# Group norm's inverse root in a recurrent layer: a power on GpSimd instead of shift and Newton rounds on VectorE

## The chip, the cores and the metric

The kernel runs on one core of one Trainium2 chip. The metric is the device time of one execution in microseconds; for the kernel before it is the median of three runs. The engines are called as in the profile: PE is TensorE's matmul, PEld its weight load, DVE is VectorE, ACT is ScalarE, POOL is GpSimd, SP is SyncE, which issues the DMAs.

## What is computed

Four layers in a row over x of shape (8, 256, 512) in float32: a recurrent layer (RWKV time mixing and a feed-forward part), a latent cross-attention layer, a second recurrent layer, and a small cross-attention layer. The change is inside the recurrent layer, in the norm over each head of 16 values that follows the recurrence:

```python
_, out = jax.lax.scan(step, s0, rkvw)          # 256 tokens, 32 heads of 16 x 16 state
og = out.reshape(b, l, h, s_)                  # s_ = 16
m = og.mean(-1, keepdims=True)
va = ((og - m) ** 2).mean(-1, keepdims=True)
og = ((og - m) / jnp.sqrt(va + 1e-05)).reshape(b, l, e) * gn_w + gn_b
x1 = x + og * g @ Wo.T
xc = _ln(x1, ln2_w, ln2_b)                     # then the feed-forward part
```

The second recurrent layer is the same with `rsqrt(var + EPS)`. Where the tokens lie on partitions there are 128 partitions x 2 token tiles x 32 heads, so the inverse root is taken of a tile of 128x64.

## The kernel before

`rwkv_layer` is called twice. It works through the 8 batch elements as a software pipeline: step t does the recurrence of element t, the group norm, output product and second layer norm of element t-1 (`st.mid`), the end of the feed-forward part of element t-2, and the projections of element t+1. `pipeline` makes the steps -2 to 1, then 2 to 5 in a hardware loop, then 6, 7 and 8. Steps 1 to 8 each hold one group norm, so there are 16 in the program. Steps 2 to 6 have the full order, step 7 uses the tables `..._LAST`, and step 8 the lists `..._END`.

Within a step each engine goes through 16 groups of the recurrence (NG = 16). After its work for group g it does the jobs that a table gives for slot g: `PE_SLOTS`, `ACT_SLOTS`, `DVE_SLOTS`, `POOL_SLOTS` (L63 to L69). The order is fixed by hand; engines wait for each other with semaphores.

For each group, GpSimd copies the start state and multiplies the loaded v by k (L643, L647; three groups ahead, `LEAD`), VectorE runs two scans (L825), then either VectorE (L830) or, for groups 3, 4, 8, 9, 13 and 15 (`R_ON_POOL`), GpSimd (L661) multiplies by r, and TensorE sums over the state with four small matmuls (L455), two groups behind VectorE (`LAG`).

The jobs around the change: C_OT centres the recurrence's output with a matmul (L400) into a PSUM buffer; ScalarE squares it (L521); under the name V_ROOT VectorE sums the squares of each head (L729, into `hvar`), scales and adds epsilon (L732, `hve`) and takes the inverse root (`inverse_root`, L706 to L721, into `hrs`); under the name C_OT VectorE multiplies the centred values by it (L773), which signals `gn_scaled`. C_GNT transposes the result (L404, through L351), and C_WO is the output product. D_FR, D_FK and D_FV are the products of the feed-forward part of the element before (L366 and L358). A_XV is a matmul on TensorE (L375), then a product on VectorE (L805) and an addition on GpSimd (L636). Two PSUM buffers are shared by all these jobs (`BUFFER`, L40): A_XV's matmul uses buffer 0, as C_OT did, and so waits for `gn_scaled`. In step 7 the matmul after it that waits for `gn_scaled` is C_GNT, and in step 8 too.

The two layer norms take their inverse roots on GpSimd, with a power of 2 columns (L621 to L626).

Of the kernel before, what the change touches and what calls it, by code (L numbers as in the profile page):

```python
# [8 lines left out]
I32 = mybir.dt.int32  # L9
ALU = mybir.AluOpType  # L10
# [9 lines left out]
S = 16  # L20
# [4 lines left out]
EPS = 1e-5  # L25
# [38 lines left out]
            [D_FV, A_XR, A_PD1, C_WO], [], [A_PD2], [A_PR, A_XG], [F_XT, A_CF], [], [F_W1]]  # L64
ACT_SLOTS = [[], [G_PG, D_XT], [A_PK, C_OT], [D_FR], [], [D_FK], [], [A_PV, C_GNT], [], [], [A_PD1], [A_PD2],
             [A_PR, V_NORM2], [V_LN1], [F_XT], [F_W1]]
DVE_SLOTS = [[A_XK], [G_PG, D_XT], [], [V_ROOT, C_OT], [A_XV], [], [A_XW], [], [C_GNT], [D_FV, A_XR],
             [V_LN1, C_WO, V_LN2], [], [], [A_PR, A_XG], [F_XT], [A_CF]]
POOL_SLOTS = [[A_XK], [], [], [], [A_XV], [], [A_XW], [], [], [], [A_XR, V_LN2], [V_LN1], [], [A_XG], [], []]  # L69
PE_LAST = [[G_PG], [D_XT], [C_OT], [], [D_FR], [C_GNT], [C_WO, D_FK], [], [], [D_FV], [E_XT], [], [E_FK], [E_FR],  # L70
           [], []]
ACT_LAST = [[], [G_PG, D_XT], [C_OT], [], [D_FR], [C_GNT], [], [], [D_FK, V_NORM2], [], [], [E_XT], [], [E_FK],
            [E_FR], []]
DVE_LAST = [[], [G_PG], [D_XT], [V_ROOT, C_OT], [], [], [C_GNT], [], [C_WO], [V_LN2], [D_FV], [], [E_XT], [], [], []]
POOL_LAST = [[], [], [], [], [], [], [], [], [V_LN2], [], [], [], [], [], [], []]
PE_END = list(END_JOBS)
ACT_END = [C_OT, C_GNT, V_NORM2, E_XT, E_FK, E_FR]
DVE_END = [V_ROOT, C_OT, D_FV, C_GNT, C_WO, V_LN2, E_XT, E_FV]
POOL_END = [V_LN2]
R_ON_POOL = (3, 4, 8, 9, 13, 15)  # L80
LAG = 2
READ_AFTER = 2
# [2 lines left out]

RING = 8
LEAD = 3
NEWTON = 3
ROOT_STEPS = 2 + 3 * NEWTON


def up_to(n, per, k):

    return n * per + k
# [7 lines left out]
def wait_apart(eng, s, sem, value):  # L102


    if not (isinstance(value, int) and value <= 0):
        eng.wait_ge(sem, value)
        eng.nop().then_inc(s["parted"], 1)
# [73 lines left out]
def rwkv_layer(nc, layer, k, sems, w, x_src, x_dst, v_rows):  # L181
# [3 lines left out]
    with ExitStack() as ctx:  # L185
# [34 lines left out]
        small = sb("small", [P, 336])  # L220
# [5 lines left out]
        hvar = small[:, 64:128]  # L226
        hve = small[:, 128:192]
        hrs = small[:, 192:256]
        nhalf = k["nhalf"]

        def cm(x):
            return x[:, :].rearrange("p (c t) -> p c t", c=NC)
# [9 lines left out]
        s = sems  # L242
# [11 lines left out]
        with nc.Block() as block:  # L254
# [79 lines left out]

            @block.tensor
            def _(pe):
                pe.wait_ge(s["zeros"], up_to(layer, 5, 5))

                def free(st, j):

# [137 lines left out]
            @block.scalar  # L478
            def _(act):
                act.wait_ge(s["weights"], up_to(layer, 16 * 2, 16 * 2))  # L480
                act.wait_ge(s["zeros"], up_to(layer, 5, 5))
                act.wait_ge(s["ready"], up_to(layer, 14, 14))

                def normalise(st, n, which, x, out):
# [120 lines left out]
            @block.gpsimd  # L605
            def _(pool):
                pool.memset(decay[0][:, :, 0:1], 0.0).then_inc(s["zeros"], 1)
                pool.memset(decay[1][:, :, 0:1], 0.0).then_inc(s["zeros"], 1)
                pool.memset(th[:, :, :], 0.0).then_inc(s["zeros"], 1)
                pool.wait_ge(s["zeros"], up_to(layer, 5, 3))  # L610
                for half in range(2):
                    row = DD * half + DM
                    pool.memset(th[row:row + 1, 0:5, :], 1.0).then_inc(s["zeros"], 1)
                pool.wait_ge(s["zeros"], up_to(layer, 5, 5))

                def inverse_root(which, n):

                    _, mv, vare, rstd, shift = norms[which]
                    sem = s["rstd" + which]
                    wait_apart(pool, s, s["moments" + which], up_to(n, 2, 2))  # L620
                    pool.tensor_scalar(vare, mv[:, :, 1], 1.0, EPS, ALU.mult, ALU.add).then_inc(sem, 1)  # L621
                    pool.tensor_scalar(shift, mv[:, :, 0], -1.0, None, ALU.mult).then_inc(sem, 1)
                    wait_apart(pool, s, sem, up_to(n, 4, 1))
                    pool.tensor_tensor(rstd, vare, nhalf[:, :], ALU.pow).then_inc(sem, 1)
                    wait_apart(pool, s, sem, up_to(n, 4, 3))
                    pool.tensor_tensor(shift, shift, rstd, ALU.mult).then_inc(sem, 1)  # L626

                def dense(st, j):
                    if j == V_LN2 and st.mid:
                        inverse_root("2", st.n(1))  # L630
                    elif j == V_LN1 and st.first:
                        inverse_root("1", st.n(-2))
                    elif j in TURN and st.ahead:
                        pool.wait_ge(s["shift_mixed"], up_to(st.n(-1), 5, TURN[j] + 1))
                        m = cm(mixed_in(st, TURN[j]))
                        pool.tensor_tensor(m, m, ext[:, :, 1:T + 1], ALU.add).then_inc(s["mixed"], 1)  # L636

                def drive(batch, n, parity, g):

                    c, jg = g // 4, g % 4  # L640
                    kv = ring[g % RING]
                    pool.wait_ge(s[f"v_ring{g % RING}"], up_to(n, 16 * (NG // RING), 16 * (g // RING + 1)))
                    pool.tensor_copy(kv[:, :, 0:1], s0[:, bass.ds(batch, 1), c, jg:S:4].rearrange("p a j -> p j a"))\  # L643
                        .then_inc(s["s0_in"], 1)
                    if g == 0:
                        pool.wait_ge(s["k"], up_to(n, 1, 1))
                    pool.tensor_tensor(kv[:, :, 1:T], kv[:, :, 1:T],  # L647
                                       kT[parity][:, c:c + 1, 0:T - 1].broadcast_to([P, 4, T - 1]),
                                       ALU.mult).then_inc(s["kv"], 1)

                def drive_ahead(st, g):
                    if g + LEAD < NG:
                        if st.wkv:
                            drive(st.t, st.n(0), st.parity, g + LEAD)
                    elif st.ahead:
                        drive(st.t + 1, st.n(-1), 1 - st.parity, g + LEAD - NG)

                def scale_by_r(st, g):
                    if st.wkv and g in R_ON_POOL:
                        pool.wait_ge(s["scanned"], up_to(st.n(0), 2 * NG, 2 * g + 2))  # L660
                        pool.tensor_tensor(ring[g % RING][:, :, :], ring[g % RING][:, :, :],  # L661
                                           rT[st.parity][:, g // 4:g // 4 + 1, :].broadcast_to([P, 4, T]),
                                           ALU.mult).then_inc(s["rs_pool"], 1)

                def body(st):
                    for g in range(NG):
                        drive_ahead(st, g)
                        for j in slots(st, g, POOL_SLOTS, POOL_LAST, POOL_END):
                            dense(st, j)
                        scale_by_r(st, g)  # L670

                pipeline(pool, layer, body)

            @block.vector
            def _(dve):
# [27 lines left out]
                        wait_apart(dve, s, s["stats" + which], up_to(n, 2, tt + 1))  # L703
                        dve.bn_aggr(mv[:, tt, :], stats[:, tt, :]).then_inc(s["moments" + which], 1)

                def inverse_root(sem, n, x, half, y):  # L706

                    done = [0]

                    def then(m):  # L710
                        m.then_inc(sem, 1)
                        done[0] += 1

                        dve.wait_ge(sem, up_to(n, ROOT_STEPS, done[0]))

                    then(dve.tensor_scalar(half.bitcast(I32), x.bitcast(I32), 1, None, ALU.logical_shift_right))
                    then(dve.tensor_scalar(y.bitcast(I32), half.bitcast(I32), -1, 0x5F3759DF, ALU.mult, ALU.add))
                    for _ in range(NEWTON):
                        then(dve.scalar_tensor_tensor(out=half, in0=y, scalar=-0.5, in1=y, op0=ALU.mult, op1=ALU.mult))
                        then(dve.tensor_tensor(half, half, x, ALU.mult))  # L720
                        then(dve.scalar_tensor_tensor(out=y, in0=half, scalar=1.5, in1=y, op0=ALU.add, op1=ALU.mult))  # L721

                def dense(st, j):
                    q = st.parity
                    if j == V_ROOT:
                        if st.mid:
                            n = st.n(1)
                            dve.wait_ge(s["squared"], up_to(n, 1, 1))
                            dve.tensor_reduce(hvar, c0[:, :].rearrange("p (h j) -> p h j", j=S), AX, ALU.add)\  # L729
                               .then_inc(s["hvar"], 1)  # L730
                            dve.wait_ge(s["hvar"], up_to(n, 1, 1))
                            dve.tensor_scalar(hve, hvar, 1.0 / S, EPS, ALU.mult, ALU.add).then_inc(s["hve"], 1)  # L732
                            dve.wait_ge(s["hve"], up_to(n, 1, 1))
                            inverse_root(s["hrs"], n, hve, hvar, hrs)
                        return
                    if j == V_LN2:
                        if st.mid:
# [29 lines left out]
                        dve.scalar_tensor_tensor(out=x[:, :, :], in0=dt_[:, :, :], scalar=0.5, in1=x[:, :, :],  # L767
                                                 op0=ALU.mult, op1=ALU.add).then_inc(s["x_new"], 1)
                    elif j == C_OT:
                        dve.wait_ge(s["hrs"], up_to(n, ROOT_STEPS, ROOT_STEPS))  # L770
                        if in_step(st.first_t, D_XT):
                            dve.wait_ge(s["dense"], st.job(D_XT))
                        dve.tensor_tensor(c1[:, :].rearrange("p (h j) -> p h j", j=S),  # L773
# [1040 lines left out]
```

## Time and profile before

| | |
|---|---|
| median of 3 runs | 3374.78 us (3372.32 to 3378.61) |
| the profiled execution | 3381.02 us, its span 3379.2 us |
| PE busy | 2897.1 us (86%) |
| DVE busy | 1726.5 us (51%) |
| ACT busy | 928.0 us (27%) |
| POOL busy | 1118.3 us (33%) |
| mean granted TensorE clock | 0.926 of full speed |

All times in rows are microseconds from the start of the span unless marked ns. In a timeline a row is a run of equal instructions: start, length, engine, line, operation, what it writes and reads, and in brackets how long the engine was idle before it and what ended that.

### The profile page before, as it was taken

The page shows a single profiled execution, that of the slowest core. Times are in us where ns is not written, and L with a number is a line of the kernel's source. Part 1 is how long each engine was busy: PE and PEld are TensorE (multiplying, and loading weights), DVE is VectorE, ACT ScalarE, POOL GpSimd, SP SyncE. Part 2 cuts the span into 40 slices and gives each one's busy share as a digit, 9 for nine tenths or more (in the row PEclk, how much of TensorE's full clock was granted, in tenths as well). Part 3 has the DMA queues.
Part 4 walks back from the last instruction along what each step waited for, and adds up shares of the span by engine and source line. Part 5 has one row for each costly group of instructions (what it writes and reads, how often), then busy time and mean ns, then how long its engine had stood idle before and what let it go on. Part 6 is the DMA issues. An engine that isn't in the chain of part 4 may idle for free. (4 is left out here: it accounts for less than half of the span.)

```text
span 3379.2 us, 37829 instructions
## 1 busy us (share of the span) xinstructions
PE 2897.1 (86%) x13616; PEld 1826.1 (54%) x13616; DVE 1726.5 (51%) x2534; ACT 928.0 (27%) x1771; POOL 1118.3 (33%) x879
## 2 busy tenths in 40 slices
PE   5778888987779999999999998676889888876888
PEld 3445555554445665666666665354555555533555
DVE  1777878778514324333243332157787777772111
ACT  2223232232214424234242332122322233221111
POOL 2766566566200000000000000056665656640000
PEclk9888899988879999999999999788899889987999
DMA  4443333333150000000000000334333333322011
GB/s 151 117 111 101 103 100 101 89 101 105 37 192 9 12 16 7 15 15 7 21 7 15 9 1 7 133 89 117 101 100 94 104 97 98 102 60 86 33 56 50
DMA packets 92084, 233.87 MB, mean 69 GB/s; under 512 B 8176, under 2 KB 18928, under 8 KB 91392
## 3 DMA queue, kind: packets, MB, share of 16 engines
q1 hardware_dynamic: 91904, 231.46, 24.1%
q8 instruction: 113, 1.85, 0.2%
q14 instruction: 67, 0.55, 0.1%
HBM read 206.30 MB, written 25.14 MB: 68 GB/s over the span
## 5 line engine op out<-in xcount | busy, mean ns | idle before, releaser
L647 POOL TENSOR_TENSOR r_ring<-r_ring,r_kT 128x1020 f32<-128x1020 f32 x256 | 602.2, 2353 | 0.0
L825 DVE TENSOR_TENSOR_SCAN r_ring<-V,r_ring 128x512 f32<-128x512 f32 x512 | 595.5, 1205 | 4.6 <-issue 4.6
L661 POOL TENSOR_TENSOR r_ring<-r_ring,r_rT 128x1024 f32<-128x1024 f32 x96 | 226.2, 2356 | 215.4 <-DVE r_ring L825 215.4
L1320 POOL TENSOR_TENSOR l_xnew<-l_xtok,l_b 128x512 f32<-128x512 f32 x16 | 19.9, 1266 | 819.1 <-DMA x_after<-l_xnew 775.6
L1241 ACT ACTIVATE l_probs<-l_probs,l_small 128x512 f32<-128x512 f32 x256 | 182.6, 714 | 303.6 <-DVE l_small L1348 303.3
L1343 DVE CUSTOM_DVE_ANT_0 l_probs<-V,l_maskb 128x512 f32<-128x512 f32 x256 | 166.9, 689 | 188.7 <-PE V L1019 188.4
L636 POOL TENSOR_TENSOR r_m<-r_m,r_ext 128x1024 f32<-128x1024 f32 x80 | 173.7, 2171 | 257.7 <-DVE r_m L805 257.7
L1003 PE MATMUL D<-l_xnT,l_w 128*128 128x256 f32 x1024 | 238.9, 388 | 1.8 <-ACT l_xnT L1301 1.8
L455 PE MATMUL O<-r_ring,red 128*32 128x256 f32 x2048 | 171.5, 428 | 75.9 <-POOL r_ring L661 62.8
L1079 PE MATMUL D<-l_w,l_hidden 128*128 128x512 f32 x512 | 234.8, 604 | 0.0
L1003 PEld LDWEIGHTS D<-l_xnT,l_w 128*128 128x128 f32 x1024 | 191.8, 192 | 68.9 <-issue 39.3
L375 PE MATMUL D<-r_th,r_w 64*128 64x256 f32 x768 | 131.8, 470 | 96.8 <-DVE r_c L773 46.8
L830 DVE TENSOR_TENSOR r_ring<-r_ring,O 128x1024 f32<-128x1024 f32 x160 | 195.4, 1221 | 33.4 <-ACT O L590 28.4
L1079 PEld LDWEIGHTS D<-l_w,l_hidden 128*128 128x128 f32 x512 | 92.7, 189 | 137.7 <-issue 137.7
L375 PEld LDWEIGHTS D<-r_th,r_w 64*128 64x128 f32 x768 | 78.4, 219 | 154.7 <-issue 70.4
L358 PE MATMUL D<-r_e,r_wfk 128*128 128x256 f32 x512 | 137.4, 435 | 27.2 <-DVE r_e L753 27.2
L1030 PEld LDWEIGHTS D<-ident,l_probs 128*128 128x128 f32 x1024 | 118.9, 141 | 53.7 <-issue 41.9
L805 DVE TENSOR_TENSOR r_m<-D,r_sx 128x1024 f32<-128x1024 f32 x80 | 97.6, 1219 | 97.0 <-PE D L375 96.4
L1019 PE MATMUL V<-l_kT,l_qT 32*128 32x512 f32 x512 | 145.9, 639 | 1.0 <-ACT l_kT L1234 1.0
L358 PEld LDWEIGHTS D<-r_e,r_wfk 128*128 128x128 f32 x512 | 112.7, 223 | 56.5 <-issue 37.7
L358 PE MATMUL D<-r_m,r_wg 128*128 128x256 f32 x512 | 140.9, 443 | 1.4 <-DVE r_uv L817 1.4
L455 PEld LDWEIGHTS O<-r_ring,red 128*32 128x32 f32 x2048 | 48.3, 113 | 170.9 <-issue 68.4
(184 smaller groups left out, 4641.5 us busy)
## 6 DMA issues: line engine op xcount, KB each, us to landing
r_ring<-v_rows SPq DMA_DIRECT2D x256, 512.0 KB
x_after<-r_xr SPq DMA_DIRECT2D x16, 512.0 KB, 6.7
l_w<-in_l_w SPq DMA_DIRECT2D x2, 4096.0 KB, 26.1
v_rows<-r_vb SPq DMA_DIRECT2D x256, 31.9 KB
r_xin<-in_x SPq DMA_DIRECT2D x8, 512.0 KB, 7.4
r_xr<-in_x SPq DMA_DIRECT2D x8, 512.0 KB, 8.1
l_xtok<-x_after SPq DMA_DIRECT2D x8, 512.0 KB, 3.7
l_ctok<-in_ctx SPq DMA_DIRECT2D x8, 512.0 KB, 3.6
```

Source lines behind the costliest of these rows:

```text
L358: m = pe.matmul(dst[:, o, :], wt[:, c, o * P:(o + 1) * P], x[:, c, :], start=(c == 0), stop=(c == NC - 1))
L375: m = pe.matmul(dst[:, 2 * half + i, :], w2[rows, f, i * P:(i + 1) * P], th[rows, f, :], start=True, stop=True)
L455: m = pe.matmul(O[32 * q:32 * q + 32, :], red[:, jg, :], ring[g % RING][:, q, :], start=(jg == 0), stop=(jg == 3))
L636: pool.tensor_tensor(m, m, ext[:, :, 1:T + 1], ALU.add).then_inc(s["mixed"], 1)
L647: pool.tensor_tensor(kv[:, :, 1:T], kv[:, :, 1:T], kT[parity][:, c:c + 1, 0:T - 1].broadcast_to([P, 4, T - 1]), ALU.mult).then_inc(s["kv"], 1)
L661: pool.tensor_tensor(ring[g % RING][:, :, :], ring[g % RING][:, :, :], rT[st.parity][:, g // 4:g // 4 + 1, :].broadcast_to([P, 4, T]), ALU ...
L825: dve.tensor_tensor_scan(half, wrep[c % 2][:, :], half, 0.0, ALU.mult, ALU.add)\
L830: dve.tensor_tensor(ring[g % RING][:, :, :], ring[g % RING][:, :, :], r_now.unsqueeze(1).broadcast_to([P, 4, T]), ALU.mult).then_inc(s["rs ...
L1003: m = pe.matmul(dst, wt[:, c, o * P:(o + 1) * P], x[:, c, :], start=(c == 0), stop=(c == NC - 1))
L1079: x = pe.matmul(rows1[tt], hidden[:, c, tt * P:(tt + 1) * P], w2[:, c, :], start=(c == 0), stop=(c == NF - 1))
L1241: act.activation(p_[:, :], p_[:, :], ACT.Exp, bias=neg[:, 2 * tt + i:2 * tt + i + 1], scale=1.0 / DH, accum_out=total[:, tt * NH + h:tt * ...
L1343: dve.tensor_tensor_reduce(probs[tt][i][:, :], V[i][:, :], maskb[:, :], 1.0, MASKED, ALU.add, ALU.max, top[:, 2 * tt + i:2 * tt + i + 1])\
```

## The change

On VectorE, V_ROOT keeps only the sum of squares. The scaling moves to GpSimd, and the shift, the subtraction from a constant and the three Newton rounds are replaced there by one power with the exponent -0.5, held in a tile of 128x64 that is filled at the start of each layer. V_ROOT is entered in GpSimd's tables at slot 3, ahead of the product with r of group 3, in the full order, in step 7 and in step 8. VectorE's job C_OT moves from slot 3 to slot 4 in the full order (there ahead of A_XV) and in step 7; in step 8 it stays behind V_ROOT. It now waits for the power's semaphore count of 1.

```diff
-DVE_SLOTS = [[A_XK], [G_PG, D_XT], [], [V_ROOT, C_OT], [A_XV], [], [A_XW], [], [C_GNT], [D_FV, A_XR],
+DVE_SLOTS = [[A_XK], [G_PG, D_XT], [], [V_ROOT], [C_OT, A_XV], [], [A_XW], [], [C_GNT], [D_FV, A_XR],
-POOL_SLOTS = [[A_XK], [], [], [], [A_XV], [], [A_XW], [], [], [], [A_XR, V_LN2], [V_LN1], [], [A_XG], [], []]
+POOL_SLOTS = [[A_XK], [], [], [V_ROOT], [A_XV], [], [A_XW], [], [], [], [A_XR, V_LN2], [V_LN1], [], [A_XG], [], []]
-DVE_LAST = [[], [G_PG], [D_XT], [V_ROOT, C_OT], [], [], [C_GNT], [], [C_WO], [V_LN2], [D_FV], [], [E_XT], [], [], []]
-POOL_LAST = [[], [], [], [], [], [], [], [], [V_LN2], [], [], [], [], [], [], []]
+DVE_LAST = [[], [G_PG], [D_XT], [V_ROOT], [C_OT], [], [C_GNT], [], [C_WO], [V_LN2], [D_FV], [], [E_XT], [], [], []]
+POOL_LAST = [[], [], [], [V_ROOT], [], [], [], [], [V_LN2], [], [], [], [], [], [], []]
-POOL_END = [V_LN2]
+POOL_END = [V_ROOT, V_LN2]
-NEWTON = 3
-ROOT_STEPS = 2 + 3 * NEWTON
...
-        nhalf = k["nhalf"]
+        nhalf, hhalf = k["nhalf"], small[:, 256:320]
...
+                pool.memset(hhalf, -0.5).then_inc(s["zeros"], 1)
...
                 def dense(st, j):
-                    if j == V_LN2 and st.mid:
+                    if j == V_ROOT:
+                        if st.mid:
+                            n = st.n(1)
+                            wait_apart(pool, s, s["hvar"], up_to(n, 1, 1))
+                            pool.tensor_scalar(hve, hvar, 1.0 / S, EPS, ALU.mult, ALU.add).then_inc(s["hve"], 1)
+                            wait_apart(pool, s, s["hve"], up_to(n, 1, 1))
+                            pool.tensor_tensor(hrs, hve, hhalf, ALU.pow).then_inc(s["hrs"], 1)
+                    elif j == V_LN2 and st.mid:
                         inverse_root("2", st.n(1))
...
-                def inverse_root(sem, n, x, half, y):
...
-                    then(dve.tensor_scalar(half.bitcast(I32), x.bitcast(I32), 1, None, ALU.logical_shift_right))
-                    then(dve.tensor_scalar(y.bitcast(I32), half.bitcast(I32), -1, 0x5F3759DF, ALU.mult, ALU.add))
-                    for _ in range(NEWTON):
-                        then(dve.scalar_tensor_tensor(out=half, in0=y, scalar=-0.5, in1=y, op0=ALU.mult, op1=ALU.mult))
-                        then(dve.tensor_tensor(half, half, x, ALU.mult))
-                        then(dve.scalar_tensor_tensor(out=y, in0=half, scalar=1.5, in1=y, op0=ALU.add, op1=ALU.mult))
...
                             dve.tensor_reduce(hvar, c0[:, :].rearrange("p (h j) -> p h j", j=S), AX, ALU.add)\
                                .then_inc(s["hvar"], 1)
-                            dve.wait_ge(s["hvar"], up_to(n, 1, 1))
-                            dve.tensor_scalar(hve, hvar, 1.0 / S, EPS, ALU.mult, ALU.add).then_inc(s["hve"], 1)
-                            dve.wait_ge(s["hve"], up_to(n, 1, 1))
-                            inverse_root(s["hrs"], n, hve, hvar, hrs)
...
-                        dve.wait_ge(s["hrs"], up_to(n, ROOT_STEPS, ROOT_STEPS))
+                        dve.wait_ge(s["hrs"], up_to(n, 1, 1))
```

The rest of the diff counts one more fill in the semaphore `zeros` (6 in place of 5, and 4 in place of 3).

## Rows read from the trace of the kernel before

**Rows 1.** The page's first part: busy time, share of the span, instructions.
```profile
PE 2897.1 (86%) x13616; PEld 1826.1 (54%) x13616; DVE 1726.5 (51%) x2534; ACT 928.0 (27%) x1771; POOL 1118.3 (33%) x879
```

**Rows 2.** Busy time by stretch: one full step, then granted clock, DMA share, GB/s.
```profile
302.90:408.90 106.00, 92.24 (x458) 58.43 (x457) 81.37 (x96) 30.06 (x55) 66.45 (x52) 0.92 0.37 100
```

**Rows 3.** Timeline of VectorE around one inverse root of a full step.
```profile
616.85 1.20 DVE L729 TENSOR_REDUCE r_small<-r_c 128x64 f32<-128x1024 f32 x1
618.07 1.33 DVE L732 TENSOR_SCALAR r_small<-r_small 128x64 f32<-128x64 f32 x1
619.44 0.20 DVE L716 TENSOR_SCALAR r_small<-r_small 128x64 int32<-128x64 int32 x1
619.67 2.22 DVE L717 TENSOR_SCALAR r_small<-r_small 128x64 int32<-128x64 int32 x1
...
624.41 1.22 DVE L773 TENSOR_TENSOR r_c<-D,r_small 128x1024 f32<-128x1024 f32 x1 [0.19 <-DVE r_small L721]
625.56 2.33 DVE L825 TENSOR_TENSOR_SCAN r_ring<-V,r_ring 128x512 f32<-128x512 f32 x2
627.98 1.22 DVE L805 TENSOR_TENSOR r_m<-D,r_sx 128x1024 f32<-128x1024 f32 x1
```

**Rows 4.** Timeline of GpSimd in the same stretch.
```profile
617.01 2.35 POOL L661 TENSOR_TENSOR r_ring<-r_ring,r_rT 128x1024 f32<-128x1024 f32 x1 [12.47 <-DVE r_ring L825]
...
619.45 2.39 POOL L647 TENSOR_TENSOR r_ring<-r_ring,r_kT 128x1020 f32<-128x1020 f32 x1
```

**Rows 5.** Timeline of TensorE in the same step.
```profile
614.54 7.13 PE L366 MATMUL D<-r_wfr,r_e 128*128 128x512 f32 x16
621.61 0.64 PE L455 MATMUL O<-r_ring,red 128*32 128x256 f32 x8
625.77 2.08 PE L375 MATMUL D<-r_th,r_w 64*128 64x256 f32 x8 [3.52 <-DVE r_c L773]
...
628.79 8.46 PE L358 MATMUL D<-r_e,r_wfk 128*128 128x256 f32 x32
...
637.75 1.14 PE L375 MATMUL D<-r_th,r_w 64*128 64x256 f32 x8
...
639.38 7.17 PE L358 MATMUL D<-r_m,r_wv 128*128 128x256 f32 x32
```

**Rows 6.** Waits: engine, line waited for, us in total, times, longest.
```profile
PE D L375 <- DVE r_c L773: 46.8, 12, 5.7
```

**Rows 7.** Lines L732 and L716: shortest, median, longest ns, first and last start.
```profile
L732 DVE TENSOR_SCALAR r_small<-r_small x16: 195/1332/1342, 203.5 to 3047.2; 128x64 f32<-128x64 f32 x16
L716 DVE TENSOR_SCALAR r_small<-r_small x16: 194/1294/2399, 203.8 to 3047.4; 128x64 int32<-128x64 int32 x16
```

**Rows 8.** Lines L624 and L626 (the layer norms' power and product), idle before L626.
```profile
L624 POOL TENSOR_TENSOR r_small<-r_small,nhalf x32: 708/720/722, 15.8 to 3069.5; 128x2 f32<-128x2 f32 x32
...
L626 POOL TENSOR_TENSOR r_small<-r_small x32: 196/197/198, 16.7 to 3070.4; 128x2 f32<-128x2 f32 x32
...
  POOL r_small L624: 5.7, 32
```

**Rows 9.** Timelines at the roots of steps 1, 7 and 8.
```profile
202.29 1.22 DVE L729 TENSOR_REDUCE r_small<-r_c 128x64 f32<-128x1024 f32 x1 [4.36 <-ACT r_c L521]
...
207.01 1.22 DVE L773 TENSOR_TENSOR r_c<-D,r_small 128x1024 f32<-128x1024 f32 x1 [0.47 <-DVE r_small L721]
...
208.29 2.08 PE L375 MATMUL D<-r_th,r_w 64*128 64x256 f32 x8 [5.66 <-DVE r_c L773]
...
818.07 1.19 DVE L729 TENSOR_REDUCE r_small<-r_c 128x64 f32<-128x1024 f32 x1
...
826.91 1.07 PE L351 MATMUL D<-ident,r_c 128*128 128x128 f32 x8 [1.67 <-DVE r_c L773]
...
898.91 1.22 DVE L729 TENSOR_REDUCE r_small<-r_c 128x64 f32<-128x1024 f32 x1 [3.26 <-ACT r_c L521]
...
904.63 1.06 PE L351 MATMUL D<-ident,r_c 128*128 128x128 f32 x8
```

**Rows 10.** TensorE by stretch: length, busy (instructions), granted clock, DMA share, GB/s.
```profile
617.00:622.20 5.20, 5.20 (x19) 1.00 0.51 128
622.30:625.70 3.40, 0.00 (x0) 0.84 0.51 128
625.80:631.00 5.20, 5.20 (x21) 0.50 0.26 64
```

## What the change is predicted to do

> **What bounds the kernel now.** I read the page first. TensorE is busy 86% of the span, VectorE 51%, GpSimd 33% [rows 1], but these are averages over four layers, and the change touches only the two recurrent ones. So I cut one of those layers into its steps, from one group norm reduction to the next: a full step takes 106.0 us, with TensorE busy 92.2, VectorE 81.4, GpSimd 66.5 [rows 2]. TensorE is idle 14 us in each step, and every engine runs an order written by hand, so a delay on TensorE or VectorE passes down the line unless there is slack at that very place. I then followed one inverse root (the step that has its reduction at 616.85) on three engines, as a time relative to t0, the start of the reduction L729.
>
> VectorE [rows 3]: reduction until t0 + 1.2, the scaling L732 1.33, the shift L716 0.20, the subtraction L717 2.22, nine Newton operations in the 2.3 us from 621.89 to 624.22, then the group norm's scaling C_OT (L773) at t0 + 7.56 for 1.22, the two scans of group 4, and the shifted mix A_XV (L805) at t0 + 11.13. GpSimd [rows 4]: the product with r of group 3 from t0 + 0.16 for 2.35, the next product with k at t0 + 2.6 for 2.39, and then nothing until it gets A_XV's result. TensorE [rows 5]: the gate product D_FR until t0 + 4.8, a head reduction, then 3.52 us idle until C_OT ends, because A_XV writes to the PSUM buffer that C_OT reads. The table of waits has this one as 46.8 us in 12 places [rows 6]. So the root is on the path: at this point TensorE waits for it, VectorE is doing it, and GpSimd waits for what is behind it.
>
> **What is removed.** On VectorE the scaling, the shift, the subtraction and nine Newton operations go: from t0 + 1.2 to t0 + 7.56, 6.4 us. The three single-source operations are long only beside GpSimd: their shortest is 0.19, L732's median is 1.33, and L716's longest 2.40 [rows 7]. In the step shown L732 ends (619.40) about when GpSimd's 2.35 us operation ends (619.36), and L717 (621.89) with its 2.39 us one (621.84). That is 3.2 us of the 6.4. (The Trainium skill, page "SBUF — State Buffer", section "SBUF: two separate sides", tells of a port pair that VectorE and GpSimd hold in turn for a whole instruction; the trace agrees, with these 1.33 and 2.22 us. By the same rule the power would hold the pair for its whole length; the scans that run beside it take one of their two sources from PSUM [rows 3], so I add nothing for that.)
>
> **What is added.** GpSimd gets the scaling (128x64) and one power (128x64), between its product with k of group 6 and its product with r of group 3, and a wait for the reduction. The wait itself is nearly free: GpSimd waits for the scans of group 3 there today (12.47 us idle, ended 1.0 us before the reduction's end) [rows 4]. But behind it are now queued the product with r of group 3, wanted by TensorE's head reduction after A_XV, and the product with k of group 7. The scaling is small: VectorE does the same 64 columns in 0.19, and I take 0.2 and two hand-offs of 0.2 (the idle before L773 is 0.19 [rows 3], before L626 0.18 in each place, 5.7 us over 32 [rows 8]). So the power starts at t0 + 1.2 + 0.6, and C_OT can start at t0 + 2.0 + P, P being its length. The two extra small fills before the layers are under 1 us and beside weight loads.
>
> **The price P** is what all depends on, and no row has a power of 64 columns. The layer norms' power (L624) has 2 columns and takes 0.720 us; a multiplication of the same 2 columns (L626) takes 0.197 [rows 8]. A two-source product of 1020 columns takes 2.35 [rows 4], so 1018 more columns cost 2.16 us, 2.1 ns each, and the 0.197 is nearly all fixed. The power's own excess is 0.523 us. Two readings:
> (a) the excess repeats per column, 0.26 us each: P = 0.2 + 64 x 0.26 = 16.9 us. If even the fixed part repeated, 32 x 0.72 = 23 us.
> (b) the excess comes once: P = 0.72 + 62 x 0.0021 = 0.85 us.
> I take (a). GpSimd's plain arithmetic shows a fixed part of only 0.197. [...] The value is an estimate from a row 32 times smaller, and between (a) and (b) lies a routine that overlaps several columns: with four at a time, 0.2 + 16 x 0.52 = 8.6 us.
> (The Trainium skill, "GPSIMD Engine Reference", section "Elementwise — side-by-side cycle accounting", puts two-input work at about 2.6 cycles per element. Read as a rule for any operation it would give reading (b); this trace agrees with it for the 1020-column product, and no row here shows it for a power.)
>
> **What is moved.** C_OT goes behind the scans of group 4 (2.33 us) and directly ahead of A_XV. VectorE can do these scans while the power runs. But A_XV now has TensorE's A_XV between it and C_OT: in the trace A_XV starts 3.57 us after C_OT starts [rows 3], of which the scans fill 2.3 today; in the new order VectorE stands idle there. In step 8 C_OT stays right behind the root, with nothing between to cover the power.
>
> **The sum with P = 16.9.** C_OT starts at t0 + 18.9.
> Ten full steps (five in each layer): C_OT was at t0 + 7.6 to 7.8; TensorE's A_XV, VectorE's A_XV and what GpSimd does next all follow at the same distance as before, and GpSimd's delayed work (product of group 3 until t0 + 21.1, of group 7 until 23.6) is about done when A_XV arrives at 22.5. Each is later by 11.2: 112 us.
> Two first steps (t = 1, one per layer): t0 is 202.29, no gate product covers, and C_OT starts at t0 + 4.72, TensorE's A_XV at 208.29 [rows 9]. Later by 14.2: 28 us.
> Two steps before the last (t = 7): TensorE's transposes of C_GNT start at t0 + 8.84 (826.91 [rows 9], t0 being 818.07); they come 11.4 later, while VectorE has two scans less to do afterwards: about 10 each, 20 us.
> Two end steps: t0 = 898.91, TensorE's transposes at 904.63 [rows 9], behind a product that hides the root. They would start at t0 + 20.2 instead of t0 + 5.7: 14.5 each, 29 us.
> Sum: 112 + 28 + 20 + 29 = 189 us. Against the profiled execution's 3381.0 us that is 3570; the median of the runs is 6 us below that execution, so I forecast 3564.
> The gate on TensorE's clock is not in the sum. After the 3.5 us idle it is at 0.50 (1.2 GHz) for the next 5 us, where it was at 1.00 (2.4 GHz) before the idle [rows 10]; A_XV takes 2.08 instead of 1.14 us and the product behind it runs slowly too [rows 5]. This loss is there in both kernels if the idle stays, and could be 0 to 2 us more per step with 15 us of idle: up to 25 us.
>
> **Rivals.**
> Flat power (b), P = 0.85: C_OT is then held by the scans alone, at t0 + 3.6, and has ended before TensorE is free at t0 + 5.4. TensorE's 3.5 us idle closes, and if the clock stays up with it, up to 0.9 us of A_XV and 1.3 of the next product come back: 3.5 to 5.7, say 4.6, in ten steps, 1 in each first step, 4 in each t = 7, nothing in the end steps, hidden behind the product. 46 + 2 + 8 = 56 us: 3319. Not 6.4 a step, since TensorE's work D_FR is late next. For it: a product's 1018 further columns cost 2.1 ns each, so columns are cheap on GpSimd as a rule. Against it: the 0.52 us excess over a multiplication, with only two columns to spend it on. The full gain holds up to P = 2.2; the change breaks even in a full step at P = 5.6 (C_OT at the old t0 + 7.6), that is at 0.085 us per column.
> Partly overlapped power, P = 8.6: C_OT at t0 + 10.6, 3.0 later in ten steps, 5.9 in the first ones, 2 in t = 7, 6 in the end steps: 30 + 12 + 4 + 12 = 58 us, 3433. Nothing in the rows speaks for four columns at a time rather than one.
> No effect: the power's cost about 5 to 6 us, or later waits taking back what is won. TensorE's other idle times in the step (behind VectorE and ScalarE) move along with it, so I give this little.
>
> **How the numbers follow.** Per-column power 0.50, partly overlapped and slower 0.18, no effect 0.05, cheap power (flat or up to 5 us) 0.27. A difference of 0.2%, 7 us, is about what measurements of this kernel can tell. Faster 0.27, within it 0.05, slower 0.68. The per-column case has its own range of 3520 (a little overlap) to 3600 (with the clock). As the cheap case holds more than 2 in 10, the range over all reaches to it: 3312 to 3600.
>
> **What would show it.** The duration of the 128x64 power on GpSimd decides: near 17 us, near 9, or near 1. With 17: VectorE idle about 15 us before L773, that wait ended by GpSimd; TensorE idle before A_XV 3.5 + 11.2 = 15 us; step length 106 + 11 = 117 us. If the power is short: no single-source VectorE operation of 1.3 or 2.2 us left, TensorE's idle before A_XV gone, VectorE waiting about 1 to 3 us for A_XV. The forecast is wrong if the power is under 5.6 us, or if the delay in a step doesn't add up over the steps.

## The result and the profile after

| | before | after |
|---|---|---|
| median | 3373.55 us (4 runs, 3370.34 to 3378.61) | 3445.18 us (4 runs, 3442.89 to 3446.03) |
| ratio | | 1.021, 95% interval 1.0192 to 1.0228 |
| profiled execution | 3381.02 us | 3445.44 us, span 3443.7 us |

The changed kernel is slower, by 71.6 us in the medians and by 64.4 us between the two profiled executions. The forecast was 3564 us, the partly overlapped rival 3433 us, the range 3312 to 3600 us.

The page's first part, of the changed kernel:

```profile
PE 2888.9 (84%) x13616; PEld 1821.6 (53%) x13616; DVE 1645.6 (48%) x2342; ACT 927.8 (27%) x1771; POOL 1291.0 (37%) x913
```

Against [rows 1] VectorE lost 81 us of work and 192 instructions (12 for each of the 16 roots), and GpSimd gained 173 us. Nearly all of that is one line. The lines of the changed root on GpSimd (shortest, median, longest ns, first and last start):

```profile
L632 POOL TENSOR_SCALAR r_small<-r_small x16: 246/246/248, 206.9 to 3102.6; 128x64 f32<-128x64 f32 x16
L634 POOL TENSOR_TENSOR r_small<-r_small x16: 10547/10557/10559, 207.3 to 3103.1; 128x64 f32<-128x64 f32 x16
```

The power of 64 columns takes 10.56 us, where the prediction took 16.9. The scaling takes 0.25.

The timelines of VectorE, GpSimd and TensorE around one root of a full step (reduction at 416.22; before: [rows 3 to 5]):

```profile
416.22 1.19 DVE L718 TENSOR_REDUCE r_small<-r_c 128x64 f32<-128x1024 f32 x1
417.33 2.33 DVE L810 TENSOR_TENSOR_SCAN r_ring<-V,r_ring 128x512 f32<-128x512 f32 x2
428.71 1.23 DVE L758 TENSOR_TENSOR r_c<-D,r_small 128x1024 f32<-128x1024 f32 x1 [9.06 <-POOL r_small L634]
432.28 1.23 DVE L790 TENSOR_TENSOR r_m<-D,r_sx 128x1024 f32<-128x1024 f32 x1 [2.34 <-PE D L373]
```

```profile
417.60 0.25 POOL L632 TENSOR_SCALAR r_small<-r_small 128x64 f32<-128x64 f32 x1 [13.68 <-DVE r_small L718]
418.04 10.56 POOL L634 TENSOR_TENSOR r_small<-r_small 128x64 f32<-128x64 f32 x1 [0.18 <-POOL r_small L632]
428.56 2.35 POOL L667 TENSOR_TENSOR r_ring<-r_ring,r_rT 128x1024 f32<-128x1024 f32 x1
430.85 0.19 POOL L649 COPY r_ring<-s 128x4 f32 x1
430.99 2.35 POOL L653 TENSOR_TENSOR r_ring<-r_ring,r_kT 128x1020 f32<-128x1020 f32 x1
433.58 2.17 POOL L642 TENSOR_TENSOR r_m<-r_m,r_ext 128x1024 f32<-128x1024 f32 x1 [0.24 <-DVE r_m L790]
```

```profile
420.98 0.64 PE L453 MATMUL O<-r_ring,red 128*32 128x256 f32 x8
430.07 2.08 PE L373 MATMUL D<-r_th,r_w 64*128 64x256 f32 x8 [8.45 <-DVE r_c L758]
432.08 1.08 PE L453 MATMUL O<-r_ring,red 128*32 128x256 f32 x8
433.09 7.56 PE L356 MATMUL D<-r_e,r_wfk 128*128 128x256 f32 x32
```

C_OT starts at t0 + 12.5, which is the prediction's t0 + 2.0 + P with the true P. VectorE idles 9.06 us for it, TensorE 8.45 us where it idled 3.2 to 3.7, and VectorE then 2.34 us for TensorE's A_XV. The waits name both (us in total, times, longest; the last line is of the kernel before):

```profile
DVE r_c L758 <- POOL r_small L634: 149.5, 16, 11.2
PE D L373 <- DVE r_c L758: 111.3, 12, 13.4
PE O L453 <- POOL r_ring L667: 66.8, 28, 9.7
...
PE O L455 <- POOL r_ring L661: 62.8, 24, 5.6
```

The second answers to [rows 6], 46.8 us there: it more than doubled, while TensorE's waits for GpSimd's products with r hardly grew. Two full steps, by stretch (busy times, then granted clock, DMA share, GB/s):

```profile
307.12:416.22 109.10, 91.95 (x458) 57.98 (x457) 75.39 (x85) 30.05 (x55) 77.25 (x53) 0.92 0.37 97
416.22:526.12 109.90, 92.18 (x457) 58.05 (x456) 75.50 (x85) 30.05 (x55) 77.26 (x53) 0.89 0.36 97
```

A step grew from 106.0 us [rows 2] to 109 or 110, though C_OT and both A_XV come 4.7 to 4.9 us later. The clock gives back a part of the difference, as shown below. In step 7 the longest wait of TensorE was not C_OT but what is queued behind the power, the product with r of group 3; in step 8 it was C_OT:

```profile
855.60 1.08 PE L453 MATMUL O<-r_ring,red 128*32 128x256 f32 x8 [8.02 <-POOL r_ring L667]
...
937.36 1.94 PE L349 MATMUL D<-ident,r_c 128*128 128x128 f32 x8 [8.02 <-DVE r_c L758]
```

### The profile page after: what moved, and what is told of

Same layout as the page of the kernel before. It is cut to its first block and busy times, and to the rows that moved or that the text cites. A ratio compares the mean times of both kernels' runs of the same rounds, so it can differ in the third digit from the quotient of the medians.

```text
span 3443.7 us, 37603 instructions
## 1 busy us (share of the span) xinstructions
PE 2888.9 (84%) x13616; PEld 1821.6 (53%) x13616; DVE 1645.6 (48%) x2342; ACT 927.8 (27%) x1771; POOL 1291.0 (37%) x913
## 5 line engine op out<-in xcount | busy, mean ns | idle before, releaser
L634 POOL TENSOR_TENSOR r_small<-r_small 128x64 f32<-128x64 f32 x16 | 168.9, 10556 | 2.9 <-POOL r_small L632 2.9
L356 PE MATMUL D<-r_e,r_wfk 128*128 128x256 f32 x512 | 126.4, 409 | 27.2 <-DVE r_e L738 27.2
L356 PE MATMUL D<-r_m,r_wk 128*128 128x256 f32 x512 | 119.9, 394 | 23.6 <-DVE r_gT L793 16.4
```

What stands on the lines that cost most here:

```text
L356: m = pe.matmul(dst[:, o, :], wt[:, c, o * P:(o + 1) * P], x[:, c, :], start=(c == 0), stop=(c == NC - 1))
L634: pool.tensor_tensor(hrs, hve, hhalf, ALU.pow).then_inc(s["hrs"], 1)
```

## The experiments

In the first four the kernel before had a median of 3373.8 us on the same chip, in the other four 3369.8.

### A power of 32 columns, and one of 2

The other columns of the inverse root hold a constant, so neither kernel computes the whole norm. The diff, to the changed kernel, is the one for 32 columns; the other has `0:2` in place of `0:32`.

```diff
-                pool.memset(hhalf, -0.5).then_inc(s["zeros"], 1)
+                pool.memset(small[:, 192:320], -0.5).then_inc(s["zeros"], 1)
...
-                            pool.tensor_tensor(hrs, hve, hhalf, ALU.pow).then_inc(s["hrs"], 1)
+                            pool.tensor_tensor(hrs[:, 0:32], hve[:, 0:32], hhalf[:, 0:32], ALU.pow).then_inc(s["hrs"], 1)
```

> The changed kernel with a power of 32 columns; the other 32 columns of the inverse root are a constant, so half of the heads are not normalised. Theory A (the loss is the power's length on the path, and the length is 0.40 us + 0.159 us per column, drawn through the two lengths seen, 0.73 us at 2 columns and 10.56 at 64): the power takes 5.5 us, the group norm's scaling starts at t0 + 7.5 as in the kernel before, full steps come out even, the first and the end steps are 3 us later each, the sum is +5 to +15 us over the kernel before (3380 to 3388). Rival B (the routine works in blocks and has a large fixed part): over 7 us for 32 columns, 20 us or more slower than before. Rival C (the loss is the new order, with C_OT behind two scans and GpSimd's product with r of group 3 behind the root): still 30 us or more slower than before at 5.5 us of power.

> The changed kernel with a power of 2 columns; the other 62 columns are a constant. This is the flat rival of the prediction made real. Theory A: the power takes 0.73 us, C_OT starts at t0 + 3.6 behind the scans of group 4, TensorE no longer idles before A_XV, 3.5 to 5.7 us per full step, 3319 us (3308 to 3335). Rival D (a step is bound elsewhere and what is gained at A_XV is lost at the next wait): within 15 us of the kernel before. Rival C (the order costs): slower than 3340.

With 32 columns: 3371.5 us, ratio 1.000 (0.9984 to 1.0016). With 2: 3282.2 us, ratio 0.9737 (0.9713 to 0.976). The power's line in each of the two kernels:

```profile
L634 POOL TENSOR_TENSOR r_small<-r_small x16: 5425/5436/5438, 201.7 to 3024.1; 128x32 f32<-128x32 f32 x16
```

```profile
L634 POOL TENSOR_TENSOR r_small<-r_small x16: 688/699/700, 206.5 to 2948.3; 128x2 f32<-128x2 f32 x16
```

From 2 to 32 columns each costs 0.158 us, from 32 to 64 0.160: a straight line with 0.38 us at its foot. So the price is in the main per column, as reading (a) had it; rival B falls. Rival C falls too: with 5.44 us of power the new order costs nothing. Theory A expected +5 to +15 us there, and the kernel came out 2 us under the one before, even within the interval. That is near the 5.6 us that the prediction gave as the break-even of a full step. TensorE's idle before A_XV is 3.0 to 3.7 us in the full steps, about as in the kernel before.

With 2 columns the gain was 92 us, where the prediction's flat rival had 56 and the expectation 3308 at the lowest. TensorE runs through without a gap, at a granted clock of 1.00 from 601.6 to 611.0 (timeline of a full step with its reduction at 596.85):

```profile
601.62 0.64 PE L453 MATMUL O<-r_ring,red 128*32 128x256 f32 x8
602.19 1.13 PE L373 MATMUL D<-r_th,r_w 64*128 64x256 f32 x8
603.25 0.64 PE L453 MATMUL O<-r_ring,red 128*32 128x256 f32 x8
603.82 7.17 PE L356 MATMUL D<-r_e,r_wfk 128*128 128x256 f32 x32
```

and eight of the ten full steps take 97 to 99.5 us, 5.6 to 8.9 less than the same steps of the kernel before (the other two, each ahead of a step 7, are shorter in both kernels). The prediction had worked out 3.5 to 5.7.

### The power made 16.9 us long

```diff
-        small = sb("small", [P, 336])
+        small = sb("small", [P, 384])
...
-                            wait_apart(pool, s, s["hve"], up_to(n, 1, 1))
+                            wait_apart(pool, s, s["hve"], up_to(n, 2, 1))
+                            pool.tensor_tensor(small[:, 336:372], hve[:, 0:36], hhalf[:, 0:36], ALU.pow).then_inc(s["hve"], 1)
+                            wait_apart(pool, s, s["hve"], up_to(n, 2, 2))
                             pool.tensor_tensor(hrs, hve, hhalf, ALU.pow).then_inc(s["hrs"], 1)
```

(a diff to the changed kernel)

> The changed kernel with one more power of 36 columns ahead, written to a place that nobody reads, so that GpSimd needs 10.56 + 0.2 + 6.1 = 16.9 us, the price on which the prediction's sum was made. It tests the sum apart from the price. If the sum was right: 189 us over the kernel before, 3563. If a late C_OT is partly made up for later, as the changed kernel's own time suggests (65 us where the sum's formula gives 84 with the true price): about 189 x 65/84 = 146, 3520. The further 6.3 us in each of 16 roots, one for one, would be 101 us over the changed kernel: 3546.

3550.5 us, ratio 1.0536 (1.0508 to 1.0564): 176.6 us over the kernel before, where the prediction's sum had 189, and 105 over the changed kernel, where one for one gives 101. The further power (6.13 us, again on the line: 0.38 + 36 x 0.16 = 6.14) moved C_OT to t0 + 18.8:

```profile
448.87 1.23 DVE L760 TENSOR_TENSOR r_c<-D,r_small 128x1024 f32<-128x1024 f32 x1 [15.37 <-POOL r_small L636]
```

```profile
450.23 2.08 PE L373 MATMUL D<-r_th,r_w 64*128 64x256 f32 x8 [14.76 <-DVE r_c L760]
...
453.25 7.54 PE L356 MATMUL D<-r_e,r_wfk 128*128 128x256 f32 x32
```

So the sum was good to 12 us at the price for which it was made; the reading by which a late C_OT is largely made up for later (146 us) falls. What failed was the price.

### The root left on VectorE, away from the shared port

```diff
-        hvar = small[:, 64:128]
-        hve = small[:, 128:192]
+        hvar, hve = (k["O"][1][:, o:o + 64] for o in (256, 320))
...
+                    if c == 1 and st.mid:
+                        act.wait_ge(s["hrs"], up_to(st.n(1), ROOT_STEPS, ROOT_STEPS))
...
-                        then(dve.scalar_tensor_tensor(out=half, in0=y, scalar=-0.5, in1=y, op0=ALU.mult, op1=ALU.mult))
-                        then(dve.tensor_tensor(half, half, x, ALU.mult))
+                        then(dve.scalar_tensor_tensor(out=half, in0=y, scalar=-0.5, in1=x, op0=ALU.mult, op1=ALU.mult))
+                        then(dve.tensor_tensor(half, half, y, ALU.mult))
```

(a diff to the kernel before)

> The kernel before, its root left on VectorE, with the sum of squares, its scaled form and the half in PSUM, so that none of the root's operations reads or writes two SBUF sides as before; each Newton round multiplies in another order (y by x first), and ScalarE's copy of r for group 4 waits for the root. Theory E (3.2 us of the 6.4 are GpSimd's hold on the shared port): no operation of the root over 0.35 us, C_OT starts at t0 + 4.4 to 5.4, TensorE's idle before A_XV falls from 3.6 to under 1 us, 30 to 45 us faster than before (3328 to 3343). Rival F (the 1.33 and 2.2 us come with the work itself or with the semaphores): unchanged, 3374, or slower by PSUM's longer access, 12 x 0.06 us in 16 roots, 12 us.

3300.9 us, ratio 0.9796 (0.977 to 0.9822): 73 us faster than the kernel before and 144 faster than the changed one, with the same computation (each Newton round multiplies in another order). VectorE around one root, then GpSimd in the same stretch:

```profile
400.45 1.20 DVE L730 TENSOR_REDUCE O<-r_c 128x64 f32<-128x1024 f32 x1
401.69 0.23 DVE L733 TENSOR_SCALAR O<-O 128x64 f32<-128x64 f32 x1
401.95 0.23 DVE L717 TENSOR_SCALAR O<-O 128x64 int32<-128x64 int32 x1
402.22 0.22 DVE L718 TENSOR_SCALAR r_small<-O 128x64 int32<-128x64 int32 x1
...
405.00 1.23 DVE L774 TENSOR_TENSOR r_c<-D,r_small 128x1024 f32<-128x1024 f32 x1 [0.19 <-DVE r_small L722]
```

```profile
400.61 2.35 POOL L662 TENSOR_TENSOR r_ring<-r_ring,r_rT 128x1024 f32<-128x1024 f32 x1 [11.50 <-DVE r_ring L826]
...
403.05 2.34 POOL L648 TENSOR_TENSOR r_ring<-r_ring,r_kT 128x1020 f32<-128x1020 f32 x1
```

The 1.33, 2.2 and 2.4 us of [rows 3, 7] are gone, though GpSimd has the same products beside them. Theory E stands and F falls: GpSimd's two-source products of 2.35 us held VectorE's short operations back while these went from SBUF to SBUF. (The Trainium skill, "SBUF — State Buffer", section "SBUF: two separate sides", has this as an exclusive lock held for the whole instruction; the runs agree, with 0.23 us where PSUM is read or written and 1.33 to 2.40 where it is not.) C_OT starts at t0 + 4.55, 3.2 earlier. But the kernel gained 73 us where 30 to 45 were expected, and TensorE's timeline shows what the expectation had left out:

```profile
406.35 1.14 PE L374 MATMUL D<-r_th,r_w 64*128 64x256 f32 x8 [0.49 <-DVE r_c L774]
407.42 0.64 PE L454 MATMUL O<-r_ring,red 128*32 128x256 f32 x8
407.99 7.17 PE L357 MATMUL D<-r_e,r_wfk 128*128 128x256 f32 x32
```

A_XV takes 1.14 us in place of 2.08, the head reduction 0.64 in place of about 1.08, the product 7.17 in place of 8.46 in the step of [rows 5]. The next run tests whether that is the clock.

### TensorE's idle time filled with matmuls that nobody reads

```diff
+                        if g == 4 and 2 <= st.first_t < B - 1:
+                            _, dc = free(st, D_FK)
+                            for i in range(6):
+                                pe.matmul(dc[:, i % NC, :], wk[:, i % NC, 0:P], wv[:, i % NC, 0:T], start=True, stop=True)
                         for j in slots(st, g, PE_SLOTS, PE_LAST, PE_END):
```

(a diff to the kernel before)

> The kernel before, with six matmuls of 128x256 (2.7 us at full clock) in the ten full steps, between TensorE's head reduction and its A_XV, into the free PSUM buffer; nobody reads them and D_FK's product overwrites them. TensorE does more work and nothing on the path gets shorter. Theory G (the idle before A_XV also costs its clock: A_XV at 2.08 instead of 1.14 us, D_FK's product at 7.66 to 8.46 instead of 7.17, the head reductions at 1.08 instead of 0.64): with the idle filled these go back to the shorter times, 2 to 3 us per full step, 3345 to 3355. Rival H (the clock follows something else, as where in the step its low phases fall): the kernel before within 7 us, or slower by the extra matmuls, up to 10 us.

3345.0 us, ratio 0.9927 (0.9909 to 0.9945): 25 us faster with more work, at the near end of what theory G expected. VectorE's C_OT and TensorE's A_XV start where they did, at t0 + 7.75 and t0 + 9.11, in the step with its reduction at 402.48. What changed is TensorE's speed behind it:

```profile
408.43 2.86 PE L475 MATMUL D<-r_wv,r_wk 128*128 128x256 f32 x12 [0.55 <-ACT r_e L517]
411.59 1.13 PE L375 MATMUL D<-r_th,r_w 64*128 64x256 f32 x8 [0.31 <-DVE r_c L777]
412.65 0.64 PE L455 MATMUL O<-r_ring,red 128*32 128x256 f32 x8
413.22 7.17 PE L358 MATMUL D<-r_e,r_wfk 128*128 128x256 f32 x32
```

TensorE by stretch (length, busy, granted clock, DMA share, GB/s), first the kernel before in its idle and the work behind it (step at 405.34), then the filled kernel in the same places, then the changed kernel:

```profile
410.80:414.40 3.60, 0.00 (x0) 0.80 0.51 129
414.50:425.70 11.20, 11.20 (x48) 0.76 0.25 68
```

```profile
408.40:411.60 3.20, 2.87 (x14) 1.00 0.51 123
411.60:422.70 11.10, 11.10 (x73) 1.00 0.30 73
```

```profile
421.70:430.00 8.30, 0.00 (x0) 0.62 0.34 83
430.10:440.60 10.50, 10.50 (x51) 0.82 0.20 51
```

Theory G stands: 3.6 us of idle also cost some 2.5 us of slower matmuls in this step, and a cause that closes the idle gets both. In the changed kernel more of the low phase (1.2 GHz) lies inside the longer idle (0.62) and less in the work behind it (0.82 against 0.76): the same product there takes 7.56 us, and 8.30 before:

```profile
417.48 8.30 PE L358 MATMUL D<-r_e,r_wfk 128*128 128x256 f32 x32
```

That gives back part of the delay.

### The two order changes alone

The kernel before with C_OT moved behind the scans, and the changed kernel with C_OT moved back ahead of them. The diff is the first's line for the full order; the table of step 7 changes in the same way, and the second kernel has both the other way round:

```diff
-DVE_SLOTS = [[A_XK], [G_PG, D_XT], [], [V_ROOT, C_OT], [A_XV], ...
+DVE_SLOTS = [[A_XK], [G_PG, D_XT], [], [V_ROOT], [C_OT, A_XV], ...
```

> The kernel before with one part of the change alone: VectorE's C_OT moved from slot 3 to slot 4, behind the two scans of group 4, the root still on VectorE. Theory A (C_OT is what TensorE waits for): C_OT, TensorE's A_XV and VectorE's A_XV each 2.3 us later per full step, and 2.3 in the first steps: +25 to +32 us, 3399 to 3406. Rival I (the order of C_OT and the scans does not matter, as VectorE does the same work): within 7 us of the kernel before.

> The changed kernel with that part undone: C_OT back in slot 3, ahead of the scans of group 4, the root still on GpSimd. Theory A: C_OT starts at t0 + 12.5 as before, the scans then fill the 2.2 us in which VectorE now waits for TensorE's A_XV: the same time, 3445 within 7 us, so the move neither costs nor gains at this length of the power. Rival I: as the move was made to cover the power, undoing it costs 2.3 us per step, 3470 or more.

The move alone: 3393.6 us, ratio 1.0079 (1.006 to 1.0098), +24. The move undone in the changed kernel: 3447.1 us, ratio 1.0239 (1.0215 to 1.0263), against 3445.2 with it. Theory A holds in both, though the first came out 1 us under its +25 to +32 (the interval is +20 to +33). With the root on VectorE the scans delay C_OT by 2.3 us for nothing. With the power on GpSimd they only change places with idle time; VectorE in the kernel with the move undone:

```profile
426.38 1.23 DVE L758 TENSOR_TENSOR r_c<-D,r_small 128x1024 f32<-128x1024 f32 x1 [11.30 <-POOL r_small L634]
427.52 2.33 DVE L810 TENSOR_TENSOR_SCAN r_ring<-V,r_ring 128x512 f32<-128x512 f32 x2
429.94 1.23 DVE L790 TENSOR_TENSOR r_m<-D,r_sx 128x1024 f32<-128x1024 f32 x1
```

11.30 us of idle before C_OT and none before A_XV, in place of 9.06 and 2.34.

### GpSimd's product ahead of the root

```diff
+                        if g == 3:
+                            scale_by_r(st, g)
                         for j in slots(st, g, POOL_SLOTS, POOL_LAST, POOL_END):
                             dense(st, j)
-                        scale_by_r(st, g)
+                        if g != 3:
+                            scale_by_r(st, g)
```

(a diff to the changed kernel)

> The changed kernel with GpSimd's product with r of group 3 ahead of the root in slot 3, not behind it. Theory A (C_OT is the path, and what is queued behind the power is ready in time in full steps): the root starts 1.1 us later, +11 us in ten full steps; in step 7 TensorE's 8.0 us wait for that product goes, but C_GNT waits for C_OT anyway: 3450 to 3460. Rival J (the products queued behind the power are what costs): faster than 3435.

3470.9 us, ratio 1.0296 (1.0272 to 1.0321), 26 us slower than the changed kernel. Rival J falls for the product with r: having it behind the power is not what costs, the power ahead of C_OT is. (The product with k of group 7 was left behind the power.) The size was off, 11 us above the range. In the step with its reduction at 417.02 TensorE's A_XV starts 1.2 us later, as expected, but the product behind it ends 2.4 later: it takes 8.79 us against 7.56, at the lower clock for longer (granted 0.73 in the 11.8 us from A_XV to the product's end, against 0.82 over the like stretch of the changed kernel).

```profile
435.10 8.79 PE L356 MATMUL D<-r_e,r_wfk 128*128 128x256 f32 x32
```

The step as a whole grew by 3.3 us; the further 0.8 is not explained. In step 7 TensorE's long wait was now C_OT, 7.7 us, and the next output product started 1.2 us later all the same.

## Why the prediction came out as it did

**What bounds the kernel there: right.** TensorE waits for the root that VectorE is doing [rows 5, 6], and every clear move of C_OT shows in the time: later by 2.3 us (order), 4.8 (the change) and 11.1 (the longer power), earlier by 3.2 (PSUM) and 4.3 (2 columns).

**C_OT at t0 + 2.0 + P, and A_XV 3.57 behind it: right.** Measured 12.5 for P = 10.56, 7.4 for 5.44, 18.8 for 16.9; VectorE's A_XV 3.57 later in the step shown.

**The price P: wrong, and this is the step that failed.** The prediction spread the power's excess over a multiplication (0.523 us at 2 columns) over these 2 columns, 0.26 us each, and took 16.9 us; the power took 10.56. Of the 117 us by which 189 was over the measured 72, 102 are this term. The kind was right, a price per column, but of the 0.7 us at 2 columns 0.38 are fixed, not 0.2, and each column costs 0.16. A row with 2 columns can't part the two, and the error was carried 32 times further. The step from "a multiplication has 0.197 of fixed cost" to "so does a power" had no row. The value lies between the ends (0.85 and 23 us); I took the upper reading where the rows didn't decide. The partly overlapped rival, 8.6 us and 3433, was nearest in time, but by luck: it assumed four columns at a time, and no run shows that any overlap.

**The sum: right in method, 12 to 15 us too high.** With P of 16.9 made real the kernel took 3550.5 us, 177 over the kernel before in place of 189. With the true P its formula has for ten full steps 10 x 4.9, for the first ones 2 x 7.8, for step 7 some 2 x 3 and for the end 2 x 8.1, together 87 us, against 72 measured: 15 too many. In the profiled executions the excess lies in the ten full steps (34 us where the formula has 49) and the two first ones (8 where it has 16). In the full step compared (405.34 before, 416.22 after), A_XV came 4.73 us later, the product behind it ended 3.99 later and the next reduction came 3.42 later. The first of these steps back is the clock, shown by the product's 7.56 against 8.30 us; the second lies in a stretch of the step where TensorE's clock is low too, and its cause I didn't test. The prediction kept the clock out of the sum, but expected that a longer idle would cost more by it, 0 to 2 us a step. The runs don't bear that out: the product behind the idle took 8.30 us after 3.7 us of idle, 7.56 after 8.45 and 7.54 after 14.76, but 8.79 after 9.66 in the last experiment. So the clock took part of the delay back here, and not by the idle's length alone.

**Step 7: size near, place wrong.** The prediction had C_GNT wait for C_OT. TensorE waited at an instruction ahead of it, 8.02 us, for GpSimd's product with r, which the prediction had named as queued behind the power but had put at no cost. The step grew by 1.9 us where the formula has 3, and in the kernel with 16.9 us of power by 8 to 9 where it has 10.

**The flat rival: right mechanism, too small.** 56 us predicted, 92 measured with 2 columns. It counted up to 2.2 us per step for the clock and took half of it. In the profiled executions the ten full steps gained 73 us (46 predicted), the two steps 7 gained 16 (8) and the end steps 7 (nothing). In a full step 2.5 us come from the clock right behind A_XV's place; where the rest above 5.7 comes from was not tested.

**What was removed: right.** Half of the root's 6.4 us was GpSimd's hold on the port, and taking only this away gained 73 us, where the whole change lost 72.

The chances: slower had 0.68 and came; the range held the time only because it was drawn over the cheap case too; the likeliest case, 3520 to 3600, missed it, and the forecast overshot by 119 us.

## What to carry to other kernels

A power on GpSimd has to be priced at the width it will have: one short instruction gives its fixed and its per-column cost only as a sum, so look for two widths before moving work there, and work out the break-even (here 5.6 us, 33 columns) first. That break-even is against the root as it was: against the root with its tiles in PSUM, whose C_OT starts at t0 + 4.55, it is by estimate 2.55 us (2.0 + P = 4.55), some 14 columns. When a short VectorE operation takes 1.3 or 2.4 us and at other times 0.2, look at what GpSimd runs beside it: moving one side of it to PSUM was worth 2% here, and moving the work to GpSimd cost 2%. A gap of TensorE is worth more than its length if the clock is low behind it; price both.

## What the runs showed of the hardware that was not expected

The power on GpSimd is close to linear in its columns: 0.70, 5.44, 6.13 and 10.56 us for 2, 32, 36 and 64, that is 0.38 + 0.16 per column, some 75 times the 2.1 ns of a further column of a product. Its length varied by 13 ns at most over 16 places.

Work that nobody reads made the kernel 25 us faster: it filled an idle of 3.6 us, and TensorE's clock stayed at 2.4 GHz (granted 1.00) there and in the 11.1 us behind it, where it had been 0.80 and 0.76.

The three single-source VectorE operations of 64 columns (L732, L716, L717 before) cost 0.22 to 0.23 us with PSUM read or written, against 0.19 to 0.20 from SBUF to SBUF with no product of GpSimd beside them: the detour costs 0.03 us each and saves up to 2.2. The Newton operations take 0.22 to 0.23 either way.
